# A table of pairs for each step, nine groups for eleven, and the exponential moved behind the second tanh in an attention pooling kernel

### What is the reference?

```python
q = jnp.broadcast_to(queries[:, None, :], (B, L, twoD))
feats = jnp.concatenate([q, user_behaviors, q - user_behaviors, q * user_behaviors], axis=-1)
h = jax.nn.sigmoid(jnp.einsum('blf,fh->blh', feats, w1) + b1)      # 512 -> 80
h = jax.nn.sigmoid(jnp.einsum('blh,hk->blk', h, w2) + b2)          # 80 -> 40
scores = jnp.einsum('blk,ko->blo', h, w3) + b3                     # 40 -> 1
scores = jnp.where(masks != 0, scores, NEG_LARGE)
attn = jax.nn.softmax(scores, axis=1)                              # over the 200 behaviours
return jnp.sum(attn * user_behaviors, axis=1)                      # (2048, 128)
```

### What was edited?

A table gives the number of pairs that TensorE widens and VectorE pools in each step: none in steps 0 to 7, then 8 pairs in steps 8 to 15, then 16 pairs in every 8 steps in the pattern 1, 2, 3, 3, 2, 2, 3, 0, and 24 pairs in the last 7 steps. The groups are 4, seven times 8, and 4 chunks. ScalarE's exponential comes behind the second layer's tanh of the same step. The split weights have three buffers in place of two, and the masks are turned into penalties at fixed steps.

```diff
-SIZES = (4, 4, 8, 8, 8, 8, 8, 4, 4, 4, 4)
+SIZES = (4, 8, 8, 8, 8, 8, 8, 8, 4)
...
-MASK_PIECES = ((0, 3), (3, 7), (7, GROUPS))
-MASK_STARTS = tuple(first for first, _ in MASK_PIECES)
+MASK_PIECES = ((0, 2), (2, 5), (5, GROUPS))
+MASK_AT_STEP = (4, 17, 41)
...
-POOL_LAG = 3
+PARTS_BUF = 3
...
+PAIRS_AT = (0,) * 8 + (2, 2, 1, 1, 1, 0, 1, 0) + (1, 2, 3, 3, 2, 2, 3, 0) * 6 + (2, 2, 4, 4, 4, 4, 4)
+STEPS = len(PAIRS_AT)
...
+def pairs_of(step):
+
+    first = sum(PAIRS_AT[:step])
+    return list(range(first, first + PAIRS_AT[step]))
...
         @block.scalar
...
+                if 0 <= i - SECOND_LAG < CHUNKS:
+                    second_tanh(i - SECOND_LAG)
                 g = group_at(i, PARTS_LAG)
                 if g is not None:
                     act.wait_ge(top_done, g + 1)
...
                     nc.scalar.activation(e[:, :], masked[:, :], ACT.Exp, bias=top[:, :], scale=-1.0,
                                          accum_out=e_sum[:, :]).then_inc(e_done, 1)
-                if 0 <= i - SECOND_LAG < CHUNKS:
-                    second_tanh(i - SECOND_LAG)
...
-                if g >= 2:
-
-                    dve.wait_ge(wide_mm, (FIRST[g - 2] + SIZES[g - 2]) * CHUNK // PAIR)
-                nc.vector.tensor_tensor(parts[:, g % 2, :], rest[:, :], part2[:, :], ALU.subtract).then_inc(parts_done, 1)
+                if g >= PARTS_BUF:
+
+                    dve.wait_ge(wide_mm, FIRST[g - PARTS_BUF + 1] * CHUNK // PAIR)
+                nc.vector.tensor_tensor(parts[:, g % PARTS_BUF, :], rest[:, :], part2[:, :], ALU.subtract).then_inc(parts_done, 1)
...
             for i in range(STEPS):
-                k = pooled_chunk(i)
-                if k is not None:
-                    pool_pair(2 * k)
+                pairs = pairs_of(i)
+                if i in MASK_AT_STEP:
+                    set_penalty(MASK_AT_STEP.index(i))
                 g = group_at(i, SECOND_LAG + 1)
+                for q in pairs[:1]:
+                    pool_pair(q)
                 if g is not None:
-                    if g in MASK_STARTS:
-                        set_penalty(MASK_STARTS.index(g))
                     find_top(g)
-                if k is not None:
-                    pool_pair(2 * k + 1)
+                for q in pairs[1:2]:
+                    pool_pair(q)
                 if g is not None:
                     split_weights(g)
+                for q in pairs[2:]:
+                    pool_pair(q)
...
-                k = pooled_chunk(i)
+                pairs = pairs_of(i)
+                early_pairs = (len(pairs) + 1) // 2
                 if i < CHUNKS:
                     first_layer(i)
...
-                if k is not None:
-                    widen(2 * k)
+                for q in pairs[:early_pairs]:
+                    widen(q)
                 if 0 <= i - SECOND_LAG < CHUNKS:
                     second_layer(i - SECOND_LAG)
                 b = batch_at(i)
                 if b is not None:
                     scores(b)
-                if k is not None:
-                    widen(2 * k + 1)
+                for q in pairs[early_pairs:]:
+                    widen(q)
```

More of the change, by code:

```diff
@@ L79, in group_of @@
     return max(g for g in range(GROUPS) if FIRST[g] <= chunk)
[L82 to L100, removed]
+PAIRS_AT = (0,) * 8 + (2, 2, 1, 1, 1, 0, 1, 0) + (1, 2, 3, 3, 2, 2, 3, 0) * 6 + (2, 2, 4, 4, 4, 4, 4)
+STEPS = len(PAIRS_AT)
+assert sum(PAIRS_AT) * PAIR == USERS
+def pairs_of(step):
+    first = sum(PAIRS_AT[:step])
+    return list(range(first, first + PAIRS_AT[step]))
 def group_at(step, lag):
@@ L167, in pooling_program @@
         part2 = sb("part2", [128, L], bf16)
-        parts = sb("parts", [128, 2, L], bf16)
+        parts = sb("parts", [128, PARTS_BUF, L], bf16)
         pooled_sb = sb("pooled_sb", [128, USERS])
@@ L463, in widen @@
                         last = nc.tensor.matmul(wide_ps[q % WIDE][TILE * c:TILE * (c + 1), m * L:(m + 1) * L], user_sel[:, u, :],
-                                                parts[:, g % 2, :], start=True, stop=True)
+                                                parts[:, g % PARTS_BUF, :], start=True, stop=True)
                 last.then_inc(wide_mm, 1)
```

### What does the profiler show before the change?

One profiled execution on the slowest core, in us unless ns is written; L12 is line 12 of the kernel. 1 busy time (PEld: TensorE's weight loads), 2 busy tenths in 40 slices (PEclk: granted clock), 3 DMA queues, 4 the chain that ended last, 5 costly groups with the idle time before them and its releaser, 6 DMA issues.

```text
span 180.1 us, 9412 instructions; the slowest of 8 cores (177.1 to 180.1 us)
## 1 busy us (share of the span) xinstructions
PE 158.1 (88%) x3880; PEld 123.8 (69%) x3880; DVE 118.4 (66%) x614; ACT 122.4 (68%) x344; POOL 99.5 (55%) x130
## 2 busy tenths in 40 slices
PE   0469987999989999999998979999899999998593
PEld 0358967867776776699967967689767777996120
DVE  5452075685046568946694656856597969789995
ACT  3049788677878787878787775778587978874000
POOL 2949857466675677557666573567477665000000
PEclk9999999999999999999999999999999999999655
DMA  7799998556675676666756473666546561000000
GB/s 136 229 310 287 311 267 226 151 151 174 192 181 178 181 194 182 179 187 177 191 152 169 149 200 91 187 176 184 187 141 188 151 205 61 4 4 4 2 27 5
DMA packets 10266, 28.69 MB, mean 159 GB/s; under 512 B 1264, under 2 KB 1392, under 8 KB 10224
## 3 DMA queue, kind: packets, MB, share of 16 engines
q1 hardware_dynamic: 10224, 28.10, 54.6%
HBM read 27.96 MB, written 0.13 MB: 156 GB/s over the span
## 4 chain that ended last, share of the span: by engine, by line
PE 67%; DVE 21%; issue 5%; DMA 3%; ACT 2%; SPq 0%; ACTq 0%; DVEq 0%
PE bank L412 30%; PE bank L430 21%; PE bank L463 9%; DVE xs L375 8%; PE bank L446 6%; DVE rest L360 4%; DVE part L358 3%; DMA xs<-in_xT 3%; DVE part L363 2%; DVE parts L368 2%; DVE masked L350 2%; ACT e L301 1%; ACT t L292 1%; DVE e_recip L356 1%; DVE bias L322 0%
## 5 line engine op out<-in xcount | busy, mean ns | idle before, releaser
L292 ACT ACTIVATE t<-bank,bias 128x200 f32<-128x200 f32 x256 | 88.7, 429 | 23.8 <-PE bank L412 14.5
L375 DVE SCALAR_TENSOR_TENSOR xs<-xs,bank 128x200 f32<-128x200 f32 x256 | 79.1, 359 | 28.2 <-PE bank L463 27.9
L412 PE MATMUL bank<-xs,wx 128*32 128x200 f32 (+1 forms) x1536 | 85.7, 337 | 10.3 <-DMA xs<-in_xT 6.9
L263 POOL TENSOR_TENSOR wx<-wx_raw,w_xbc 128x320 f32<-128x320 f32 x63 | 55.1, 875 | 50.0 <-PE bank L412 49.5
L412 PEld LDWEIGHTS bank<-xs,wx 128*32 128x32 f32 (+1 forms) x1536 | 55.0, 106 | 21.0 <-issue 13.2
L430 PE MATMUL bank<-t,w_all 128*32 128x200 f32 (+1 forms) x1024 | 62.3, 333 | 2.7 <-issue 2.7
L463 PE MATMUL bank<-parts,user_sel 128*32 128x200 bf16 x1024 | 55.8, 262 | 5.3 <-DVE xs L375 2.7
L463 PEld LDWEIGHTS bank<-parts,user_sel 128*32 128x32 bf16 x1024 | 35.1, 98 | 20.9 <-issue 8.8
L253 POOL TENSOR_TENSOR wx_raw<-early_sb 128x320 f32<-128x320 f32 x63 | 46.8, 743 | 3.3 <-DMA early_sb<-in_early 3.3
L430 PEld LDWEIGHTS bank<-t,w_all 128*32 128x32 f32 (+1 forms) x1024 | 35.9, 100 | 8.1 <-issue 4.0
L280 ACT ACTIVATE t<-bank 128x400 f32<-128x400 f32 x64 | 32.7, 511 | 4.2 <-PE bank L430 3.9
(11 more groups left out here) (25 smaller groups left out, 16.2 us busy)
## 6 DMA issues: line engine op xcount, KB each, us to landing
xs<-in_xT SPq DMA_DIRECT2D x64, 400.0 KB, 3.8
valid_i<-in_masks SPq DMA_DIRECT2D x2, 400.0 KB, 6.1
later_sb<-in_later SPq DMA_DIRECT2D x1, 316.5 KB, 7.5
valid_i<-in_masks SPq DMA_DIRECT2D x1, 300.0 KB, 11.2
early_sb<-in_early SPq DMA_DIRECT2D x1, 288.0 KB, 3.0
out<-pooled_sb SPq DMA_DIRECT2D x1, 120.0 KB, 1.7
out<-pooled_sb SPq DMA_DIRECT2D x1, 8.0 KB, 1.4
```

Of the source, the lines that this page charges most:

```text
L263: nc.gpsimd.tensor_tensor(wx[:, i % WBUF, :, :], wx_raw[:, i % 2, :, :], w_xbc[:, :].rearrange("p (a h) -> p a h", a=1).broadcast_to([128, ...
L292: last = nc.scalar.activation(t1[:, i % 2, j, :], z1_ps[n][:, m * L:(m + 1) * L], ACT.Tanh, bias=bias1[:, j, i:i + 1], scale=0.5)
L375: nc.vector.scalar_tensor_tensor(x_of(u), x_of(u), 1.0, wide_ps[q % WIDE][:, m * L:(m + 1) * L], ALU.mult, ALU.mult, accum_out=pooled_sb[: ...
L412: last = nc.tensor.matmul(z1_ps[n][at:at + units, m * L:(m + 1) * L], wx[:, i % WBUF, j, h:h + units], x_of(i * CHUNK + j), start=True, st ...
```

### What were the times without the change?

| What | Value |
|---|---|
| Time, median of 3 (lowest to highest) | 183.04 us (182.72 to 183.91) |
| Profiled execution: its time, and the span of its slowest core | 182.19 us, 180.1 us |
| Busy: TensorE, ScalarE, VectorE, GpSimd | 158.1, 122.4, 118.4, 99.5 us |
| TensorE busy in the eight windows from 25 to 165 us, added | 133.3 of 140 us |
| Granted TensorE clock, mean of the slowest core | 0.966 |
| Granted clock from 165 to 181 us | 0.59 |
| Matmuls: first layer, second layer, widening, scores (busy) | 85.7, 62.3, 55.8, 15.7 us |
| tanh of the first layer, tanh of the second (busy) | 88.7, 32.7 us |
| Pooling, with the read of its sum (busy) | 79.1 + 21.1 us |

### What was predicted before the run?

TensorE was taken to bound the kernel until about 163 us, then VectorE's poolings. The terms summed as 183.0 - 4.0 (idle time) - 0.7 (fewer widenings) + 1.1 (tail) = 179.4 us; predicted 179.5 us, range 177.0 to 182.3 us.

### Faster or slower?

The edit saved 2.6% of the run time.

The kernel after takes 180.14 us (median of 5 runs, 177.35 to 180.85), the kernel before 182.91 us (median of 5, 181.87 to 183.91). The ratio is 0.9741, with a 95% interval from 0.9684 to 0.9798; it leaves out the runs that count as slow, among them three of the five of the kernel after, so that it rests there on 177.35 and 179.1 us, while the medians of all runs differ by 1.5%. The profiled execution took 179.1 us, with spans of 172.0 to 177.3 us over its cores; before, the spans were 177.1 to 180.1 us.

The account below looks back on a forecast made before the run.

Parts of the forecast that it names:

- The bound: Whole kernel: TensorE bounds it until about 163 us, VectorE's poolings from there.
- The chief reason: ScalarE at a group's end: exponential waits, both tanhs queue behind it; mostly by moving it, 4 of 6.7 us return.
- TensorE's 6.7 us of idle time: TensorE's idle time before the change, over the eight windows from 25 to 165 us, put mostly down to ScalarE.
- the step without a pair: After each split VectorE gets a step without poolings, so TensorE need not wait for a free bank; no separate size.
- the fewer collisions: At group ends on ScalarE: two groups fewer remove two collisions of exponential and tanhs; no separate size.
- The size: Ahead of the tail: 4.0 us of TensorE's idle time back, and 0.7 us from widening two pairs fewer.
- The price of a pair: TensorE's widening ahead of the tail: 0.35 us a pair, so two pairs fewer save about 0.7 us.
- The tail: After step 63: 24 pairs left where there were 22, at 0.57 us a pair, costing 1.1 us more.
- The other side: ScalarE's slack in steps without widening is too little, idle time only moves, kernel stays at 184 us; no separate chance.

### Why was the prediction nearly right in the time and wrong in its chief reason?

**The time.** Forecast were 179.5 us. The kernel takes 180.14 us where it took 182.91 us, 1.5% less by these medians and 2.6% less by the ratio of the result, which the percentages below follow. That the forecast came so close is in part luck: about the expected time came back, but not from where it was expected.

**The bound.** I took TensorE to bound the kernel until the layers end, and VectorE's poolings from there. That held: after, TensorE is busy 19.93 and 19.99 us in two windows of 20 us in the middle of its slowest core, and the poolings hold the last 13.8 us, behind the extreme of the last group's scores.

**The chief reason was wrong.** I put most of TensorE's 6.7 us of idle time down to the exponential standing ahead of the second layer's tanh on ScalarE, and expected 4 us back, for the most part from turning the two round. With the order turned round alone the kernel took 185.46 us, 1.4% more than the kernel before beside it. With everything but the order changed it took 181.18 us, 2.3% less, against 2.6% for the whole. The step that failed was to read the exponential in the chain of waits as the thing that holds TensorE up. Another wait stood close behind it: with the order alone TensorE waits for the split weights, 2.5 to 5.7 us on a core where it had been 0.8 to 2.1 us. The trace of before already spoke against this step. On the core and in the window of the 6.7 us (core 3, 25 to 165 us) TensorE's waits for ScalarE add to 0.8 us, those for the split to 0.8 us and those for GpSimd to 0.2 us; 4.2 us are gaps for which no engine is named, and the rest are waits of under 0.15 us. From that view:

```profile
PE bank L430 <- issue: 2.7, 3, 1.3
PE bank L463 <- DVE parts L368: 0.8, 3, 0.3
...
PE bank L412 <- ACT t L292: 0.5, 1, 0.5
...
PE bank L446 <- ACT t L280: 0.3, 1, 0.3
```

**The main cause** is the nine groups together with the table of pairs. Nine groups alone took 181.9 us, 1.3% less than before: two splits fewer, where two groups of four had taken 19.3 us and one of eight 18.6 us. The table, with its third buffer and the new place of the mask work, takes the old order from there to 2.3% less, a step whose intervals overlap a little, and the new order from 0.3% less (183.62 us) to 2.6% less. It does so by taking VectorE's split off TensorE's path. Of the chain of waits VectorE has 21% before, 20% with nine groups alone, 27% with the order alone, 24% with groups and order, 10% with all but the order and 9% with the whole change. TensorE's waits for other engines, from 14 to 150 us, had a median over the cores of 2.6 us before, 1.4, 5.1 and 4.4 us with those first three edits, 0.6 us with all but the order, and none with the whole change; these waits are only a part of the 4.2 us by which the first-layer stretch got shorter, and the rest is not itemised here. Distance alone does not do it. Nine groups and the new order with widening one step later, still with two pairs in every step, had no wait for the split and waits of 1.7 to 4.6 us for a free PSUM bank in their place; VectorE had 20% of the chain, and the kernel was only 0.7% faster than before. That the step without a pair, at the end of each eight, lets VectorE catch up after a split fits this, but the pattern was not tried without the distance. I had named that step and the fewer collisions, but as additions to the order and not as the cause.

The third buffer of split weights had nothing to free in the kernel before: VectorE's idle time ahead of the write of the last part is 0.4 us in all, over eleven groups, and 0.3 us after, over nine. Whether the table would wait with two buffers is not shown. Neither it nor the new place of the mask work (three instructions, 2.3 us of VectorE in all before) was tried alone.

**The size.** I expected 4.0 us back, and 0.7 us more because two pairs fewer are widened before the tail. The stretch from the first to the last first-layer matmul got 4.2 us shorter in the median over the cores, all told (153.4 to 149.2 us), and 2.3 us on the slowest core (154.6 to 152.3 us), which also began 1.5 us earlier, at 5.4 us and not at 6.9 us. The price of a pair was mis-sized: 0.35 us is what the chain shows for a widening that follows a wait, and 0.17 us (8 matmuls) one that follows other matmuls; two pairs are worth 0.3 us and not 0.7 us.

**The tail.** Two more pairs in the tail, from the extreme of the last group's scores to the last pooling, were forecast to cost 1.1 us; it grew from 12.6 to 13.8 us on the slowest cores, 1.2 us.

**The other side.** The danger named was that the idle time only moves and the kernel ends at 184 us. For the order alone the idle time did move, at 185.46 us, but what ran short was not ScalarE's slack: the split on VectorE came too late for the widening. With the table TensorE waits for no split.

### What carries over to other kernels?

Before crediting idle time to an engine, add up the waits by the engine named: here ScalarE had 0.8 of 6.7 us. A wait in the chain names the last of several that end close together; look at what the same engine would wait for next, and by how much later that is. Where one engine's long block (here 3.6 us from top to last part) meets a stream in another's order, place the consumer far enough behind the block and leave the stream a gap in which the blocked engine catches up: here the distance alone only swapped the waits, and the two together took them away. On eight cores, judge by the spread as well: a schedule that is 4 us better in the median gave 2.8 us on the slowest core.

### What did the runs show of the hardware that was not expected?

**A granted clock of 0.81.** In the trace of after six of the eight cores run part of the time at 0.81 of full speed, between the granted clocks of 0.50 and 1.00 (1.2 and 2.4 GHz). Core 1, busy time by engine in windows of 2 us, the third number from the end being the granted clock:

```profile
18.00:20.00 2.00, 2.00 (x48) 1.42 (x44) 0.00 (x0) 1.35 (x5) 0.98 (x3) 0.83 1.11 360
20.00:22.00 2.00, 2.00 (x44) 1.45 (x40) 0.38 (x2) 1.25 (x4) 1.41 (x2) 0.81 0.87 260
...
24.00:26.00 2.00, 2.00 (x50) 1.67 (x46) 0.99 (x2) 1.83 (x7) 1.54 (x3) 0.96 0.97 370
```

In this stretch 24 first-layer matmuls take 1.23 us on the chain, where they take 1.01 us in the kernel before. Such stretches came to neighbouring cores together (0 and 1, 2 and 3, 4 and 5, 6 and 7), in the trace of after and in those of the order alone, nine groups alone, both, and all but the order, so also in kernels no faster than before; they came to no core in the trace of before or in that with widening one step later. That does not make them a mark of the change: on the chip on which those four ran, the kernel before had mean granted clocks of 0.93 to 0.97 on its cores in the runs behind the ratios, like theirs (0.92 to 0.98), and on the chip of the run with widening one step later both stayed at 0.96 to 0.98. What brings them is open. The Trainium skill, page "TensorE: Matmul & The Clock Gate", Part 1, tells of a peak-current limiter that takes a whole die to 13/16 of the clock, and says that operands of zeros don't trip it. The level of 0.81 agrees. That a whole die falls does not always hold here: in after, cores 0 to 3 all fell near 20 us and near 66 us, but of the other die cores 4 and 5 fell and 6 and 7 stayed at 1.00. On zeros these runs can't decide: with x of zeros no core fell to 0.81, and with x as given a run on the same chip had none either.

**Gaps in which TensorE waits for its program.** TensorE stops at the same place of the program on several cores, for very different times: here with 12 of the 16 matmuls of a batch of scores still to come, for 0.35 us on core 0 of after, and on its core 1 and on core 3 of after with x of zeros for longer.

```profile
31.08 0.71 PE L439 MATMUL bank<-t,w_pick 128*32 128x200 f32 x12 [1.68 <-issue]
```

```profile
32.93 0.89 PE L439 MATMUL bank<-t,w_pick 128*32 128x200 f32 x12 [2.82 <-issue]
```

Core 1 of after lost 4.9 us to such gaps and core 0 lost 1.3 us, at the same mean granted clock of 0.98 over the first-layer stretch; their spans are 177.3 and 172.3 us. This is the largest difference that the trace shows between the slowest core and a fast one.

The traces show what these gaps go with. In the nine traces, from 14 to 150 us, there are 271 of them over 0.15 us. Counted in TensorE's matmuls, the places at which they come lie multiples of 124 apart, to within 3, in every kernel and on every core. And every one of the 271 ends 0.95 to 1.65 us after a transfer of 16,384 bytes has landed on the queue that the page calls "q8 instruction", which carries 31 such transfers on a core; of all of TensorE's matmuls there, sampled by every 37th, only 12% start that close behind a landing. So TensorE waits there for the next piece of its own program. This is read from the times and not tried by an edit. The gaps have a median over the cores of 1.65 us before and 2.65 us after, and of 2.4 and 4.2 us with x of zeros: part of what the change gives back is lost to them. Behind the gap of 2.82 us, in which TensorE stood still, the granted clock fell to 0.50, that is to 1.2 GHz (and to the same level on core 2, behind one of 2.07 us):

```profile
30.00:32.00 2.00, 0.11 (x3) 1.00 0.96 286
32.00:34.00 2.00, 1.07 (x21) 0.83 0.30 119
34.00:36.00 2.00, 2.00 (x35) 0.50 0.03 10
```
